# A decoder layer with a selective scan: all engines' orders beside the scan set anew

## The edit

The tables that place the work beside the units are set anew, now with half units, so that ScalarE can do something between the first and the last four decays of a unit. The last pair's four units become two units of 8 states for tile 14 and two for tile 15, with a y group, bank columns, copy, turn and gating of their own for each. B of unit 1's states is spread by TensorE and copied by VectorE (`b1`) instead of read back from DRAM. GpSimd's first drive comes behind the product of unit 1, not of unit 0. The context's means are made by ScalarE in the middle of the units and spread by two DMAs. The last unit's product is done in two halves. TensorE does 1 slice (of 8) of a gate tile ahead of the means' matmul where it did 5, and 18 warming matmuls at the start where it did 10. The core of the diff:

```diff
+RUNS = NU * ST
+LAST = UNITS - UPS
+GROUPS = SUBS + 1
...
-GATE_TILES = {2: [4], 3: [5], 4: [6], 5: [7], 7: [8], 8: [9], 9: [10], 10: [11], 12: [12], 13: [13], 14: [14], 15: [15]}
-DT_PE = {0: 1, 4: 2, 9: 3, 13: 4}
-OUT_TILES = {**{18 + t: t for t in range(NI - 4)}, 31: NI - 4}
-SOFT_ACT = {0: 1, 4: 2, 9: 3, 13: 4}
-LOG_ACT = {0: 1, 5: 2, 9: 3, 13: 4}
-STEP_DVE = {1: 1, 6: 2, 11: 3, 14: 4}
-DRIVE_DVE = {1: 1, 7: 2, 15: 3, 23: 4}
-GATE_ACT = {1: 0, 7: 1, 11: 2, 16: 3}
-GATE_DVE = {3: 0, 8: 1, 12: 2, 17: 3}
+GATE_TILES = {2: [4], 3: [5], 5: [6, 7], 6: [8], 8: [9], 9: [10], 10: [11], 12: [12], 13: [13], 14: [14], 15: [15]}
+DT_PE = {0: 1, 3: 2, 8: 3, 13: 4}
+OUT_TILES = {17: [0], 18: [1, 2], 19: [3], 21: [4], 22: [5], 23: [6], 25: [7, 8], 26: [9], 27: [10], 29: [11], 31: [12]}
+BACK_PE = {5.5: 0, 9.5: 1, 13.5: 2, 18: 3, 22: 4, 25.5: 5, 29.5: 6}
+LATE_SUMS = [6, 10, 14, 15, 18, 19, 22, 26, 27, 31]
+SOFT_ACT = {0.5: 1, 3.5: 2, 8.5: 3, 13.5: 4}
+LOG_ACT = {1: 1, 5.5: 2, 9.5: 3, 15: 4}
+GATE_ACT = {1.5: 0, 7: 1, 11.5: 2, 16: 3}
+ROWS_ACT = {6: 0, 9.5: 1, 13.5: 2, 17: 3, 21.5: 4, 25.5: 5, 29: 6}
+
+POOL_DRIVES = {1: 3, **{UPS * s: UPS * s + UPS - 1 for s in range(1, SUBS)}}
+BY_POOL = sorted(POOL_DRIVES.values())
+POOL_PAIRS = sorted({q // UPS for q in BY_POOL})
+KMEAN_ACT = {19.5: 0, 20.5: 1, 23.5: 2}
+STEP_DVE = {2.5: 1, 7: 2, 12.5: 3, 17: 4}
+DRIVE_DVE = {3: 1, 7: 2, 15: 3, 22: 4}
+GATE_DVE = {3: 0, 8: 1, 13: 2, 17.5: 3}
+GATED_DVE = {7: 0, 11.5: 1, 15: 2, 19: 3, 23: 4, 27: 5, 30.5: 6}
...
-        Y, YT = YB[0:L, 0:ST * P], YB[:, ST * P:ST * (P + L)]
+        Y = [YB[0:L, 0:ST * P]] * (SUBS - 1) + [YB[0:L, 0:P], DA[0][0:L, 0:P]]
+        YT = [YB[:, ST * P:ST * (P + L)]] * (SUBS - 1) + [YB[:, ST * P:ST * P + L], DA[0][:, P:P + L]]
...
+        def run_of(q, r):
+
+            if q < LAST:
+                return ST * (q // UPS) + r % ST, NU * (q % UPS) + r // ST
+            return NI - ST + (q - LAST) // 2, RUNS * ((q - LAST) % 2) + r
...
+        def group(tile):
+
+            return min(tile // ST, SUBS - 1) if tile < NI - 1 else SUBS
...
+        def group_end(g):
+
+            return UPS * (g + 1) if g < SUBS - 1 else UNITS - 2 * (GROUPS - 1 - g)
...
+            sp.wait_ge(kmean_ready, 3)
+            sp.dma_start(kmean_row.rearrange("(p c) -> p c", p=SC), kmean[:, :]).then_inc(kmean_stored, 16)
+            sp.wait_ge(kmean_stored, 16)
+            sp.dma_start(kmean_all[:, :], kmean_row.partition_broadcast(P)).then_inc(kmean_in, 16)
...
             for q in range(UNITS - 1):
-                n0 = NU * (q % UPS)
-                if q % UPS == 0:
-                    pool_inputs(q // UPS)
+                if q in POOL_DRIVES and BY_POOL.index(POOL_DRIVES[q]) == len([d for d in BY_POOL if d // UPS < POOL_DRIVES[q] // UPS]):
+                    pool_inputs(POOL_DRIVES[q] // UPS)
                 if q == 0:
                     pool.wait_ge(bc_copied, 2)
                 elif q < UPS:
                     pool.wait_ge(bc_in[q - 1], 16)
                 pool.wait_ge(scan_done, q + 1)
-                c_n = bc_all[:, n0:n0 + NU, 1, :].unsqueeze(2).to_broadcast([P, NU, ST, L])
-                hc = h[:, q % STATES, :, :, :]
-                pool.tensor_tensor(hc, hc, c_n, ALU.mult).then_inc(hc_done, 1)
-                if q % UPS == 0:
-                    last_drive(q // UPS)
+                hc = shaped(q, h[:, q % STATES, :, :])
+                pool.tensor_tensor(hc, hc, by_state(q, 1), ALU.mult).then_inc(hc_done, 1)
+                if q in POOL_DRIVES:
+                    drive(POOL_DRIVES[q])
...
+            for q in range(UNITS):
+                if q < UNITS - 1:
+                    decays(q + 1, range(RUNS // 2))
+                beside(q)
+                if q < UNITS - 1:
+                    decays(q + 1, range(RUNS // 2, RUNS))
+                beside(q + 0.5)
+
+            y_rows(GROUPS - 2)
+            y_rows(GROUPS - 1)
...
+                if first:
+                    if 0 < g < GROUPS - 1:
+                        pe.wait_ge(v_ready, g)
+                    tiles = range(*group_tiles(g).indices(NI))
+                    pe.wait_ge(xd_ready, tile // GT + 1)
+                    if g == GROUPS - 1:
+                        pe.wait_ge(hc_done, q + 1)
+                    for i, t in enumerate(tiles):
+                        turn(Y[g][:, i * P:(i + 1) * P], xd[:, t, :], start=(i == 0), stop=False)
+                if q < UNITS - 1:
+                    pe.wait_ge(hc_done, q + 1)
+                for r in range(RUNS):
+                    if q == UNITS - 1 and r % (RUNS // 2) == 0:
+                        pe.wait_ge(last_hc, r // (RUNS // 2) + 1)
+                    i = r % ST if q < LAST else 0
+                    last = turn(Y[g][:, i * P:(i + 1) * P], h[:, q % STATES, r, :], start=False,
+                                stop=(q + 1 == group_end(g) and r == RUNS - 1))
...
-            gate_tile(0, range(5, 8))
-            gate_tile(1, range(0, 2))
+            gate_tile(0, range(5, 6))
             pe.wait_ge(mean_in, 16)
             pe.wait_ge(sq_ready, 1)
             pe.matmul(M[0][0:SSM, 0:L], lhsT=mean_w[:, :], rhs=ssm_sq[:, :], start=True, stop=True).then_inc(mean_full, 1)
-            gate_tile(1, range(2, 7))
+            gate_tile(0, range(6, 8))
+            gate_tile(1, range(0, 3))
             pe.wait_ge(wdt_in, 16)
             pe.wait_ge(ones_ready, 2)
             pe.wait_ge(ts_ready, 1)
             dt_tiles(0)
             pe.wait_ge(bc_ready, 1)
-            broadcast(0)
-            gate_tile(1, range(7, 8))
-            gate_tile(2, range(0, 6))
-            broadcast(1)
-            gate_tile(2, range(6, 8))
+            broadcast(0, 0, YB).then_inc(bc_full, 1)
+            broadcast(0, NU, DA[1]).then_inc(b1_full, 1)
+            gate_tile(1, range(3, 8))
+            pe.wait_ge(bc_copied, 1)
+            broadcast(1, 0, YB).then_inc(bc_full, 1)
+            gate_tile(2)
...
+            out_tile(NI - 3, [0])
+            y_back(GROUPS - 2)
+            out_tile(NI - 3, [1])
             sum_states(UNITS - 2)
-            context_means()
             sum_states(UNITS - 1)
-            out_tile(NI - 3, [0])
-            y_back(SUBS - 1)
-            out_tile(NI - 3, [1])
-            for t in (NI - 2, NI - 1):
-                out_tile(t, [0])
+            out_tile(NI - 2, [0])
+            y_back(GROUPS - 1)
             out_tile(NI - 2, [1])
+            out_tile(NI - 1, [0])
...
+            dve.wait_ge(b1_full, 1)
+            dve.tensor_copy(b1[:, :, :].rearrange("p n t -> p (n t)"), DA[1][:, 0:NU * L]).then_inc(b1_copied, 1)
+            dve.wait_ge(b1_copied, 1)
+            restart(1)
             for q in range(UNITS):
-                if q in DRIVE_DVE and DRIVE_DVE[q] != 1:
-                    drive_inputs(DRIVE_DVE[q])
-                if 0 < q < UNITS - 1 and (q + 1) % UPS != UPS - 1:
+                beside(q)
+                if UPS - 1 <= q < UNITS - 1 and q + 1 not in BY_POOL:
                     drive(q + 1)
-                if q in STEP_DVE:
-                    step_sizes(STEP_DVE[q])
-                if q in DRIVE_DVE and DRIVE_DVE[q] == 1:
-                    drive_inputs(DRIVE_DVE[q])
-                if q in GATE_DVE:
-                    silu_gate(GATE_DVE[q])
-                if q % UPS == 2 and q >= UPS:
-                    gated(q // UPS - 1)
+                beside(q + 0.5)
                 scan(q)
-                if q == 0:
-                    drive(1)
+                if q < UPS - 1 and q + 1 not in BY_POOL:
+                    drive(q + 1)
                 if q == UNITS - 1:
                     dve.wait_ge(scan_done, UNITS)
-                    hc = h[:, q % STATES, :, :, :]
-                    dve.tensor_tensor(hc, hc, bc_all[:, NS - NU:NS, 1, :].unsqueeze(2).to_broadcast([P, NU, ST, L]),
-                                      ALU.mult).then_inc(last_hc, 1)
-            gated(SUBS - 1)
+                    for a, b in ((0, RUNS // 2), (RUNS // 2, RUNS)):
+                        hc = h[:, q % STATES, a:b, :]
+                        dve.tensor_tensor(hc, hc, by_state(q, 1)[:, a:b, :], ALU.mult).then_inc(last_hc, 1)
...
+            gated(GROUPS - 2)
+            gated(GROUPS - 1)
```

More of the change, by code:

```diff
@@ L213, in drives, with by_state, by_tile, shaped @@
         def drives(units):
-            return units - units // UPS
+            return units - len([q for q in BY_POOL if q < units])
+        def run_of(q, r):
+            if q < LAST:
+                return ST * (q // UPS) + r % ST, NU * (q % UPS) + r // ST
+            return NI - ST + (q - LAST) // 2, RUNS * ((q - LAST) % 2) + r
+        def by_state(q, s):
+            n0 = run_of(q, 0)[1]
+            if q < LAST:
+                return bc_all[:, n0:n0 + NU, s, :].unsqueeze(2).to_broadcast([P, NU, ST, L])
+            return bc_all[:, n0:n0 + RUNS, s, :]
+        def by_tile(q, pair):
+            if q < LAST:
+                return pair.unsqueeze(1).to_broadcast([P, NU, ST, L])
```

(115 more changed lines are left out.)

67 lines of the change are left out of this document (40 added, 27 removed).

## The program it belongs to

```python
proj = layernorm(x) @ W_in.T                 # (112, 4096)
x, gate = proj[..., :2048], proj[..., 2048:]
x = silu(conv_b + causal conv of 4 taps(x))
ts, B, C = rms(x @ W_x.T, each part by itself)   # 64 + 16 + 16 columns
dt = softplus(ts @ W_dt.T + b_dt)            # (112, 2048)
A = -exp(A_log)                              # (2048, 16)
def step(state, (dt_t, B_t, C_t, u_t)):      # state (2048, 16)
    state = state * exp(dt_t[:, None] * A) + (dt_t * u_t)[:, None] * B_t[None, :]
    return state, sum over 16 (state * C_t)
y = (scan of step over 112 positions + x * D) * silu(gate)
x1 = x_in + y @ W_out.T
n = layernorm(x1)
x2 = x1 + softmax(n @ ctx.T) @ ctx           # 375 context rows
out = x2 + layernorm(x2) * w_sum + w_dense @ expert_bias   # top 8 of 64 of a softmax router
```

## Baseline

| | before |
|---|---|
| median of 3 runs | 191.91 us (191.75 to 193.03) |
| the profiled execution | 192.41 us |
| span of its slowest core (core 1) | 190.6 us; the cores: 186.0 to 190.6 us |

### Its profile

How to read it: one execution, slowest core, us unless ns; L and a number is a source line. 1 busy time by engine, 2 the same in 40 slices (tenths; PEclk the granted TensorE clock), 3 DMA queues, 4 the chain that set the end, 5 groups by cost and what they waited for, 6 DMA issues and landing times.

```text
span 190.6 us, 3059 instructions; the slowest of 8 cores (186.0 to 190.6 us)
## 1 busy us (share of the span) xinstructions
PE 164.3 (86%) x1081; PEld 134.3 (70%) x1081; DVE 131.4 (69%) x180; ACT 115.8 (61%) x361; POOL 98.1 (51%) x67
## 2 busy tenths in 40 slices
PE   6799999799975699898797934999989969999983
PEld 6599999799875699887696822666445636457671
DVE  1526445354548995899986998996999994334564
ACT  2415323235797869798989789786788895022141
POOL 1000101011131989578869689798799994930000
PEclk9979899999997569999999995799999999999998
DMA  7899999993069999999998953357300000000003
GB/s 162 254 302 340 340 308 207 378 304 143 6 137 293 342 340 341 276 220 178 222 223 233 331 206 130 121 126 213 111 2 0 0 0 3 0 0 0 0 0 96
DMA packets 9416, 32.82 MB, mean 172 GB/s; under 512 B 1298, under 2 KB 1650, under 8 KB 9209
## 3 DMA queue, kind: packets, MB, share of 16 engines
q1 hardware_dynamic: 8890, 32.08, 58.1%
q10 hardware_dynamic: 512, 0.56, 1.1%
HBM read 32.17 MB, written 0.47 MB: 171 GB/s over the span
## 4 chain that ended last, share of the span: by engine, by line
PE 44%; DVE 20%; ACT 12%; DMA 10%; POOL 7%; issue 3%; SPq 1%; DVEq 0%; ACTq 0%; POOLq 0%
PE decay L492 17%; DVE h L796 12%; PE shared L565 8%; ACT decay L407 7%; PE y L475 6%; DMA bc_all<-bc_rows 5%; POOL h L312 4%; PE shared L492 4%; DMA wr<-w_in 4%; DVE drv L783 3%; POOL drv L296 3%; PE decay L661 3%; DMA bc_rows<-bc 2%; PE y L503 1%; PE y L674 1%
## 5 line engine op out<-in xcount | busy, mean ns | idle before, releaser
L407 ACT ACTIVATE decay<-dt,a_neg 128x111 f32<-128x111 f32 x256 | 73.3, 339 | 15.4 <-DVE h L796 15.3
L312 POOL TENSOR_TENSOR h<-h,bc_all 128x896 f32<-128x896 f32 x31 | 65.4, 2116 | 17.2 <-DVE h L796 17.1
L796 DVE TENSOR_TENSOR_SCAN h<-decay,drv 128x896 f32<-128x896 f32 x32 | 64.2, 2013 | 0.9 <-ACT decay L407 0.9
L475 PE MATMUL y<-ident,h 128*112 128x128 f32 x256 | 34.0, 279 | 9.1 <-POOL h L312 9.1
L475 PEld LDWEIGHTS y<-ident,h 128*112 128x112 f32 x256 | 29.1, 137 | 15.3 <-POOL h L312 12.8
L492 PE MATMUL shared<-xnT,wr 128*128 128x112 f32 x256 | 34.7, 292 | 1.7 <-DVE dt L746 1.7
L492 PEld LDWEIGHTS shared<-xnT,wr 128*128 128x128 f32 x256 | 33.0, 208 | 2.2 <-DVE dt L746 2.0
L492 PE MATMUL decay<-xnT,wr 128*128 128x112 f32 x256 | 32.9, 290 | 1.4 <-DVE xs L726 1.1
L492 PEld LDWEIGHTS decay<-xnT,wr 128*128 128x128 f32 x256 | 31.9, 206 | 1.8 <-DVE xs L726 1.3
L565 PE MATMUL shared<-wr,v 128*112 128x512 f32 x64 | 31.8, 621 | 0.0
L726 DVE SCALAR_TENSOR_TENSOR xs<-decay,cst,xs 128x111 f32<-128x111 f32 (+2 forms) x48 | 15.9, 332 | 19.8 <-ACT xs L352 18.6
(11 more groups left out here) (120 smaller groups left out, 142.2 us busy)
## 6 DMA issues: line engine op xcount, KB each, us to landing
wr<-w_in SPq DMA_DIRECT2D x32, 512.0 KB, 16.1
wr<-w_out SPq DMA_DIRECT2D x16, 512.0 KB, 15.2
kv<-ctx SPq DMA_DIRECT2D x1, 1500.0 KB
kT<-ctx_t SPq DMA_DIRECT2D x1, 1500.0 KB, 34.3
bc_all<-bc_rows SPq DMA_DIRECT2D x3, 448.0 KB, 6.8
wx<-w_x SPq DMA_DIRECT2D x1, 768.0 KB, 16.9
wdt<-w_dt SPq DMA_DIRECT2D x1, 520.0 KB
rw<-w_router SPq DMA_DIRECT2D x1, 256.0 KB, 12.1
```

The costliest lines, as they stand in the source:

```text
L312: pool.tensor_tensor(hc, hc, c_n, ALU.mult).then_inc(hc_done, 1)
L407: ins = act.activation(decay[q % DECAYS][:, n, i, 1:L], dt[:, tile, 1:L], ACT.Exp, scale=a_neg[:, tile, n0 + n:n0 + n + 1])
L475: return pe.matmul(o, lhsT=i, rhs=ident[0:k, 0:k], start=start, stop=stop, is_transpose=True)
L796: dve.tensor_tensor_scan(h[:, q % STATES, :, :, :].rearrange("p n i t -> p (n i t)"), D[q % DECAYS][:, 0:NU * ST * L], drv[:, q % DRIVES, ...
```

## Forecast, written ahead of the run

VectorE was taken to bound the scans, with about 10.8 us idle to win; 0.5 + 2.5 + 4.2 + 2.2 = 9.4 us, less 1 us for new waits, gave 183.5 us, range 179.5 to 188.5.

## Measured

New time over old: 0.967, so faster.

| | before | new |
|---|---|---|
| median (4 runs each) | 192.32 us (191.75 to 193.03) | 186.06 us (185.25 to 188.70) |
| ratio new / before | | 0.967 (95% interval 0.962 to 0.973) |
| the profiled execution | 192.41 us | 188.70 us |
| span of core 1 in it | 190.6 us | 181.6 us |
| mean span of the 8 cores in it | 188.0 us | 182.4 us |

The kernel is 6.3 us faster; 183.5 us was forecast, and the time lies in the range.

A forecast was written before the change was run, and what follows sets the result against it.

The forecast's parts named there:

- the middle: Among the scans: waits for y turned back and for step sizes, 7.1 us, would give 4 to 4.5 us back.
- the start: Up to unit 3's scan: 0.5 us ahead of the scans and 2.5 us at unit 3's scan, 3.0 us forecast.
- the tail: Last product to first residual add: 7.4 us would become about 5.2 us, 2.2 us less.
- VectorE bounds the scans; what can be won is its idle time.: Between about 53 and 158 us VectorE is busy some 94 of 105 us; about 10.8 us idle can be won.
- I take off 1 us for new waits.: Whole kernel: 1 us taken off the summed gain of 9.4 us for waits the change might add.
- 0.5 us ahead of the scans: Ahead of the scans: means' matmul waits for one gate-tile slice, not five, saving about 0.5 of 1.1 us.
- Unit 3's scan moves by 2.5 us: Early scans: unit 3's scan moves from 66.0 to about 63.5 us; B's 0.6 us copy falls mostly in idle time.
- The way to be slower: Seven later hand-overs of y's bank meet TensorE in 1.7 to 3.4 us tiles: near 196 us; slower by over 1%, 0.07.

## Looking back

### Why the prediction held, and which terms missed

The direction and the range were right, the gain was 6.3 us and not the 8.4 of the forecast (191.9 to 183.5). **The cause of the gain is the order**: in the kernel before, VectorE stood idle for 9.7 us from its wait for the first scan to the last scan (mean of the cores), in the new one for 1.3 us, and unit 3's scan to the last takes 83.8 us and not 89.0. With the old order tables put into the new kernel it took 193.4 us beside 193.0 us of the kernel before, VectorE idled 9.0 us, and that stretch took 87.8 us. Everything else in the change, without the new order, won nothing that the runs show (mean span of all cores 188.2 us in ten runs, beside 187.8 us of the kernel before in thirteen). That the sum came near is in part luck: the middle gave 5.2 us where 4.2 was forecast, while the start gave 0.1 of 3.0 us and the tail 1.0 of 2.2 us.

- **"VectorE bounds the scans; what can be won is its idle time."** Right, and it went further than forecast: nearly all the idle time went.
- **"4 to 4.5 us of the 7.1 us of waits back in the middle, since TensorE must sum a unit within one scan."** 5.2 us, and it would have been 7.7. The waits for y and for the step sizes vanished, with nothing kept back, but `u = dt * x` grew from 0.40 and 0.61 us to 1.40, 1.37, 1.46 and 1.87 us, 3.9 us in all on core 1 (the first of the four lies in the start). With GpSimd made to wait for these four operations they took 0.4 and 0.6 us, and the stretch 81.3 us.
- **What the forecast left out: TensorE's clock and what GpSimd holds up.** With all tables old the stretch took 87.8 us, so the order gave 4.0 of the 5.2 us in the same structure. The other 1.2 us lie around unit 6. In the kernel before, on the five cores whose granted clock was 0.50 to 0.79 from 62 to 70 us, VectorE waited 1.5 to 2.8 us for the step sizes there and 0.5 us for y; on the other three, whose dip came earlier or not at all (0.93 to 1.00 in these 8 us), it waited 0.6 us and not for y. The clock is not alone in this: with the old tables put back all eight cores waited 0.6 us at 0.79 to 1.00. In the kernel before GpSimd's product of unit 1 stood behind its first drive, and TensorE stood idle for it for 3.4 us on the core with the longest wait and for 1.8 us on one of the three. The new order bears such a dip: with the new tables and B of unit 1 from DRAM one core had 0.50 there, and its stretch was 83.7 us. Later, ahead of unit 22, VectorE waited 1.2 to 2.5 us for y in the kernel before, whose clock from 110 to 130 us was 0.76 to 0.84 on every core (0.74 to 0.87 with the old tables, 1.00 on seven cores of the new kernel and 0.91 on one). The two causes were not separated in either place.
- **"I take off 1 us for new waits."** There were hardly any (0.4 us of idle time on six cores, the wait for the first scan included). The cost came as a longer busy time, which no view of waits shows.
- **"0.5 us ahead of the scans, since the means' matmul waits for one slice and not five."** From the copy of the projected B, C and step-size rows to the scaled B and C it took 2.32 us before and 2.21 us after: 0.1 us. The step read TensorE's slices on the chain as the wait, and left out that VectorE's copy (0.27 us) and square (0.31 us) ran beside them and had to come first.
- **"Unit 3's scan moves by 2.5 us, the copy of B costs nothing much."** The copy did hide: scaled B to first scan took 4.9 us either way. But the stage took 11.8 us before and 11.7 us after as a mean. The 12.75 us of the profiled core was near the worst of eight, two of which had 10.0 to 10.1 us before the change: the step took one core's wait for a transfer as every core's. With B of unit 1 from DRAM again, and GpSimd's first drive early again, the stage took 11.0 us (four cores 10.1 to 10.5 us, four 11.7 to 12.0 us), and the kernel 186.6 us; the undisturbed cores of the new kernel all took 11.1 us. VectorE's own work fills that stage there, the stretched `u` of 1.40 us in it. To take the stretch away was not enough: with GpSimd's drive of unit 3 held back until `u` was done, `u` took 0.37 us, but the scan then waited 0.84 us for the drive, and the stage took 11.0 us.
- **"The tail gives 2.2 us, since tile 15 alone needs half of the copy, turn and gating."** It gave 1.0 us, for another reason. TensorE's matmuls on core 1 before and after, from the sum of unit 29 to the residual add (at 165.24 and 156.19 us):

```profile
156.69 1.09 PE L475 MATMUL y<-ident,h 128*112 128x128 f32 x8 [1.36 <-POOL h L312]
157.62 1.88 PE L565 MATMUL shared<-wr,v 128*112 128x512 f32 x4
159.33 1.04 PE L475 MATMUL y<-ident,h 128*112 128x128 f32 x8
160.21 0.49 PE L475 MATMUL decay<-ident,kmean 125*128 125x125 f32 x3
160.53 1.04 PE L475 MATMUL y<-ident,h 128*112 128x128 f32 x8
161.40 1.02 PE L565 MATMUL shared<-wr,v 128*112 128x512 f32 x2
162.26 0.36 PE L475 MATMUL y<-ident,y_t 112*128 112x112 f32 x2
162.46 3.60 PE L565 MATMUL shared<-wr,v 128*112 128x512 f32 x8
```

```profile
148.72 1.09 PE L536 MATMUL y<-ident,h 128*112 128x128 f32 x8 [0.15 <-POOL h L364]
149.64 1.02 PE L632 MATMUL shared<-wr,v 128*112 128x512 f32 x2
150.50 0.26 PE L536 MATMUL y<-ident,y_t 112*128 112x112 f32 x1
150.60 1.02 PE L632 MATMUL shared<-wr,v 128*112 128x512 f32 x2
151.46 0.27 PE L536 MATMUL decay<-ident,xd 128*112 128x128 f32 x1
151.57 1.91 PE L536 MATMUL decay<-ident,h 128*112 128x128 f32 x16
153.31 1.02 PE L632 MATMUL shared<-wr,v 128*112 128x512 f32 x2
154.17 0.26 PE L536 MATMUL decay<-ident,y_t 112*128 112x112 f32 x1
154.27 1.88 PE L632 MATMUL shared<-wr,v 128*112 128x512 f32 x4
```

  In both lists TensorE has no gap after the first line: its queue, let go by GpSimd's product of unit 29, sets the end. Output tile 12 (x4, 1.72 us) has moved ahead of that sum and the spreading of the means (0.32 us) is gone, but the second half of tile 14 (0.86 us) now stands ahead of the add: 8.55 us became 7.47. Two runs bear this out. With the last product's halves 0.9 us shorter the tail stayed at 6.39 us. With y's hand-over tables old again, and so tile 12 behind the sum, it took 8.0 us on the four least disturbed cores, as the 1.7 us of that tile say. So moving tile 12 is what shortened the tail; with it behind the sum the separate tiles 14 and 15 leave the tail 0.6 us longer than it was.
- **The way to be slower** (all seven hand-overs of y's bank come later and meet TensorE in long tiles; by the tables six of the seven come later) did not happen with the tables as they are: one wait of 0.5 us on one core. Something near it is real, though: with the old hand-over of y under the new gate and output places VectorE waited 5.1 us for y on three of the four least disturbed cores, with `u` stretched as well (1.40, 2.11 and 1.86 us), and the kernel took 197.8 us.

One part stays open: the first scan stood 0.7 us later in the mean of the cores. Two cores make it: cores 4 and 6 reached it at 55.1 and 54.8 us, the other six at 52.5 us on the mean. On these two TensorE had worked 8.8 of the 12 us from 24 to 36 us (9.9 to 12.0 us on the others), and its granted clock from 36 to 46 us was 0.83 and 0.85; on the other six, and on all eight of the kernel before, it was 1.00. Whether the 18 warming matmuls or the load of the weights have a part in it was not tried.

### What to carry to other kernels

Where one engine bounds a stage, count its idle time and then place what it waits for by half steps; but a placement is one set, and a part of it undone can be worse than all of it undone (197.8 us with y's hand-over alone put back, 193.4 us with all tables put back). Check after a re-ordering whether busy times have grown: an operation that used to fall into another engine's pause may now run into it, and no list of waits shows that. For a tail, list the queue of the engine that feeds the end; shortening what hangs beside a queue without gaps moves nothing.

### What the runs showed of the hardware

**VectorE and GpSimd exclude each other where both read from SBUF and VectorE has two SBUF inputs.** `u = dt * x` and the last product (two SBUF inputs each) stretched to the end of GpSimd's instruction; the scans and the drives, one of whose inputs lies in PSUM, kept their 2.0 and 1.07 us beside the same GpSimd work. The Trainium skill says so in "SBUF — State Buffer", section "Who interferes with whom": a VectorE instruction with two SBUF inputs contends with a GpSimd instruction that reads SBUF, one with at most one SBUF input does not. By that rule the trace agrees: 1.87 us against 0.61 us.

**The loser can wait for more than one instruction.** With GpSimd's eight key tiles queued without a gap, a product of 0.6 us of VectorE took 9.9 us and came behind all eight. In the new kernel, where the same tiles also followed GpSimd's last product without a gap, the first half took 1.37 us and the second 1.50, so VectorE got in between. What decides between the two was not found; a wait that keeps GpSimd's key tiles behind the product ended it (1.92 us for both halves).

**TensorE's clock fell after it had stood idle, and its next output tile took nearly twice as long.** TensorE on core 1 of the kernel before, from the turn of a group's y to two output tiles (left out between them: sums of units):

```profile
116.82 0.63 PE L475 MATMUL y<-ident,y_t 112*128 112x112 f32 x2 [3.32 <-ACT y_t L416]
117.25 3.62 PE L565 MATMUL shared<-wr,v 128*112 128x512 f32 x4
...
122.93 1.88 PE L565 MATMUL shared<-wr,v 128*112 128x512 f32 x4
```

It stood idle for 3.3 us ahead of the first line, and for 2.2 us ahead of the sum before that; the granted clock was 0.61 from 114 to 116 us, 0.50 (1.2 GHz) from 116 to 120 us, and 1.00 (2.4 GHz) from 122 us on. The same four matmuls took 3.62 us and then 1.88 us. In the new kernel TensorE was busy for 17.0 to 18.0 of these 20 us (110 to 130) where in the kernel before it had been for 14.5 to 18.3 us, and the clock stayed at 1.00 on seven of the eight cores.

**A dip of TensorE's clock sets the slowest core.** The rows from 50 to 62 us of cores 1 and 6 in the new kernel (length, busy time of TensorE, its weight loads, VectorE, ScalarE and GpSimd with their instructions, granted clock, DMA share, GB/s):

```profile
50.00:62.00 12.00, 10.45 (x87) 9.71 (x86) 11.46 (x12) 11.51 (x38) 6.53 (x4) 1.00 0.94 261
```

```profile
50.00:62.00 12.00, 12.00 (x62) 11.39 (x63) 7.83 (x10) 7.01 (x23) 2.76 (x3) 0.61 0.63 172
```

At a granted clock of 1.00 (2.4 GHz) TensorE had pauses; at 0.61, a mean between that level and 1.2 GHz, it was busy throughout, the spreading of C came late, the decays behind it too (VectorE waited 3.1 us for them), and first scan to unit 3's took 14.0 us and not 11.1. The cores so struck differ from run to run: two in the new kernel's profile, four in that of the kernel where GpSimd waits for both VectorE's `u` and its last product. In the profile of the kernel before no core was below 0.84 from 50 to 62 us; its dips in this part came later, most of them between 60 and 70 us.
